# Layer 1's attention in a four-layer gated block: three product banks, sums on ScalarE, values on 64 rows, routing inside the loop

## The diff under test

- Layer 1's products go round a ring of three banks (`bank_p0`, `bank_p1`, `bank_t1`), which the routing's small products share; all transposes go through `bank_t0`.
- ScalarE squares each head by itself with its accumulator as the sum; it takes the exponentials of each head straight from the scores with the negated maximum as bias, and sums them the same way. VectorE's sums and its subtraction go. The score scale moves into `gcol`.
- The value product contracts over the 64 rows that count, from row tiles loaded two deep; layer 3's `masked_attention` does the same with the old tiles.
- `routing` holds the steps of one tile; layer 1's loop runs them one to two tiles behind. `moe_part` becomes `route_part` (layers 0 and 2) and `expert_part`. There are two DRAM scratches, used by turns, and both are cleared.
- In `expert_part` GpSimd issues the stores of the finished blocks; SyncE only loads.

```diff
+        scratch = [nc.dram_tensor(f"expert_rows_{n}", (SCRATCH_BLOCKS * P, DIM), F32, kind="Internal").ap() for n in range(2)]
...
+                for one in scratch:
+                    act.dma_start(one.rearrange("(p r) d -> p (r d)", p=P).rearrange("p (a b) -> p a b", b=ZEROS),
...
+        def routing(layer, key, nw, xn_r, xT_r):
...
+            def dve_stats(dve, i):
+                sts, mv = small(i, 0, 6), small(i, 6, 2)
+                dve.bn_stats(sts, x[:, i, :]).then_inc(sem(stats), 1)
...
+            def dve_apply(dve, i):
...
+                dve.tensor_scalar(xn_r[:, i % XR, :], x[:, i, :], mv[:, 0:1], rs, ALU.subtract, ALU.mult)\
...
+            def pe_turn(pe, i, bank):
+                pe.wait_ge(sem(applied), at(applied, i, 1))
+                for k in range(KC):
+                    mm = pe.transpose(bank[:, k * P:(k + 1) * P], xn_r[:, i % XR, k * P:(k + 1) * P], ident[:, :])
...
+            def pe_logits(pe, i, bank):
...
+                for k in range(KC):
+                    mm = pe.matmul(bank[:, 0:EXPERTS], xT_r[:, i % 2, k, :], wr[:, k, :], start=(k == 0), stop=(k == KC - 1))
...
+            def pe_rank(pe, i, bank):
+                pe.wait_ge(sem(chosen), at(chosen, i, 1))
+                pe.matmul(bank[:, 0:EXPERTS], earlier[:, :], small(i, 64, EXPERTS), start=True, stop=False)
+                return pe.matmul(bank[:, 0:EXPERTS], ones[:, :], carried[:, i, :], start=False, stop=True).then_inc(sem(ranked), 1)
...
+            def pool_scatter(pool, i, n):
+                pool.wait_ge(sem(slotted), at(slotted, i, 1))
+                pool.indirect_dma_start(scratch[layer % 2], bass.IndirectOffsetOnAxis(slots_i[:, n, i:i + 1].bitcast(U32), 0),
+                                        xn_r[:, i % XR, :], None).then_inc(scattered[i % XR], 16)
...
+                @block.gpsimd
+                def _(pool):
                     def store_rows(j):
-                        sp.wait_ge(sem(kept), at(kept, j, 1))
-                        r = sp.value_load(block_row[0:1, j:j + 1], min_val=0, max_val=SCRATCH_BLOCKS - 1)
-                        sp.dma_start(scratch_blocks[r], rows_out[:, j % RING, :]).then_inc(rows_stored[j % RING], 16)
...
+                        pool.dma_start(scratch_blocks[layer % 2][r], rows_out[:, j % RING, :]).then_inc(rows_stored[j % RING], 16)
...
+            turn_bank = bank_t[0]
+            ring = [bank_p[0], bank_p[1], bank_t[1]]
+
+            def job_bank(k):
+                return ring[job_no[k] % 3]
...
                     def turn(i, j):
-                        pe.wait_ge(sem(normed), at(normed, i, j + 1))
-                        if j >= 2:
-                            pe.wait_ge(sem(qkT), at(qkT, i, j - 1))
+                        pe.wait_ge(sem(job_free), at(job_free, 0, job_no["qk", i, j] + 1))
+                        turn_free_for(("qk", i, j))
                         for h in range(4):
...
+                    def values(i, g):
...
+                        for b in range(2):
+                            for a in range(2):
+                                half = slice(a * SEQ, (a + 1) * SEQ)
+                                mm = pe.matmul(values_bank(g, a)[:, b * 256:(b + 1) * 256], c_rows[i % 2][half, b, :],
+                                               PT[half, g, :, b * SEQ:(b + 1) * SEQ], start=True, stop=True)
...
+                        project(i, 4)
                         turn(i, 2)
-                        project(i, 4)
...
                         turn(i, 3)
+                        if i >= 2:
+                            route_rank(i - 2)
                         project(i, 5)
...
                         score(i, 0)
...
+                        project(i, 6)
                         turn(i, 4)
-                        project(i, 6)
                         turn(i, 5)
+                        if back:
+                            sum_heads(i - 1, 3)
                         project(i, 7)
...
+                        if i + 1 < TILES:
+                            turn_x(i + 1)
+                        turn_probs(i, 0)
+                        if back:
+                            route_turn(i - 1)
                         turn(i, 6)
-                        turn_probs(i, 0)
                         turn(i, 7)
...
+                        values(i, 0)
                         score(i, 1)
...
                     def square(i, j):
...
-                        act.activation(stage[:, j % 2, :], bank_p[j % 2][:, :], ACT.Square).then_inc(sem(sq), 1)
...
+                        for h in range(4):
+                            ins = act.activation(stage[:, j % 2, h * P:(h + 1) * P], bank[:, h * P:(h + 1) * P], ACT.Square,
+                                                 accum_out=ssq[:, 4 * j + h:4 * j + h + 1])
...
                     def exps(i, g):
-                        act.wait_ge(sem(sub), at(sub, i, g + 1))
-                        act.activation(E[:, g, :, :], E[:, g, :, :], ACT.Exp, scale=score_scale).then_inc(sem(ex), 1)
+                        act.wait_ge(sem(smx), at(smx, i, g + 1))
+                        for h in range(8):
+                            ins = act.activation(E[:, g, h, :], bank_s[g][:, h * SEQ:(h + 1) * SEQ], ACT.Exp,
+                                                 bias=smax[:, g, 0, h:h + 1], accum_out=ssum[:, g, 0, h:h + 1])
...
                         for a, c in enumerate((c_even, c_odd)):
-                            mm = pe.matmul(banks_o[n][:, a * 256:(a + 1) * 256], c[:, b, :],
-                                           PT[:, g, :, b * SEQ:(b + 1) * SEQ], start=True, stop=True)
+                            half = slice(a * SEQ, (a + 1) * SEQ)
+                            mm = pe.matmul(banks_o[2 * g + a][:, b * 256:(b + 1) * 256], c[half, b, :],
+                                           PT[half, g, :, b * SEQ:(b + 1) * SEQ], start=True, stop=True)
...
+            if layer != 1:
+                route_part(layer, key, w_count[key])
+            expert_part(layer, key, hid)
```

More of the change, by code:

```diff
@@ L32 @@
 DRAWN = 4
+XR = 4
 LISTING = 14
@@ L91, in block_ends @@
             for one in in_use:
-                one[2] += n * one[1]
+                one[2] += (n if one[3] is None else one[3]) * one[1]
             del in_use[:]
@@ L114, in flamingo_kernel @@
         block_no = sb("block_no", [1, NB])
-        scratch = nc.dram_tensor("expert_rows", (SCRATCH_BLOCKS * P, DIM), F32, kind="Internal").ap()
-        scratch_blocks = scratch.rearrange("(r p) d -> r p d", p=P)
+        scratch = [nc.dram_tensor(f"expert_rows_{n}", (SCRATCH_BLOCKS * P, DIM), F32, kind="Internal").ap() for n in range(2)]
+        scratch_blocks = [one.rearrange("(r p) d -> r p d", p=P) for one in scratch]
         small = {
@@ L411, in route_signals, with route_part @@
                         place=S("place_steps", 2), slots=S("slots_ready", 1), weights=S("gate_weights", 2))
[L413 to L419, removed]
+        def route_part(layer, key, nw):
             wr = router[:, layer, :, :]
@@ new lines, in list_blocks, with step, by_expert @@
+        def list_blocks(dve, layer):
+            steps = [0]
+            def step(ins):
+                steps[0] += 1
+                ins.then_inc(listed, 1)
+                dve.wait_ge(listed, LISTING * layer + steps[0])
+            def by_expert(ap, n):
+                return ap.unsqueeze(1).broadcast_to([1, n, EXPERTS])
+            dve.wait_ge(totals, layer + 1)
+            step(dve.tensor_tensor(b_count, bank_y[0:1, 0:EXPERTS], carried[0:1, 0, :], ALU.subtract))
+            step(dve.tensor_tensor(b_cmp[:, :, 0:TILES], b_count.unsqueeze(2).broadcast_to([1, EXPERTS, TILES]),
+                                   tile_rows[0:1, :].unsqueeze(1).broadcast_to([1, EXPERTS, TILES]), ALU.is_gt))
+            step(dve.tensor_reduce(b_num, b_cmp[:, :, 0:TILES], AX, ALU.add))
+            step(dve.tensor_tensor(b_tri, by_expert(b_num, EXPERTS), upto[0:1, :, :], ALU.mult))
+            step(dve.tensor_reduce(b_end, b_tri, AX, ALU.add))
+            step(dve.tensor_scalar(b_skip, b_num, -1.0, float(TILES), ALU.mult, ALU.add))
+            step(dve.tensor_tensor(b_past, block_no[0:1, :].unsqueeze(2).broadcast_to([1, NB, EXPERTS]),
+                                   by_expert(b_end, NB), ALU.is_ge))
+            step(dve.tensor_reduce(b_exp, b_past, AX, ALU.add))
+            step(dve.tensor_tensor(b_past, b_past, by_expert(b_skip, NB), ALU.mult))
+            step(dve.tensor_reduce(b_row, b_past, AX, ALU.add))
+            step(dve.tensor_tensor(b_row, b_row, block_no[0:1, :], ALU.add))
+            step(dve.tensor_scalar(b_exp, b_exp, float(EXPERTS - 1), None, ALU.min))
+            step(dve.tensor_copy(block_row[0:1, :], b_row))
+            step(dve.tensor_copy(block_exp[0:1, :], b_exp))
@@ L630, in moe_part, with expert_part @@
+        def expert_part(layer, key, hid):
+            chunks = -(-hid // P)
+            wgu = [view(ffn_w, k * EXPERTS * 2 * hid, EXPERTS, 2 * hid) for k in range(KC)]
```

(189 more changed lines are left out.)

418 lines of the change are left out of this document (228 added, 190 removed).

## The program it belongs to

```python
def _L1_xattn_ref(hidden_states, encoder_hidden_states, Wq, Wk, Wv, Wo, gq, gk):
    ...
    q = rmsnorm(q, gq)
    k = rmsnorm(k, gk)
    scores = jnp.einsum('bqhd,bkhd->bhqk', q, k) * scale
    attn = jax.nn.softmax(scores, axis=-1)
    out = jnp.einsum('bhqk,bkhd->bqhd', attn, v)
    ...
    return out @ Wo
...
x = x + jnp.tanh(g_xattn[1]) * _L1_xattn_ref(_layernorm(x, axis=-1), ctx_1024, ...)
x = x + jnp.tanh(g_ffn[1]) * _L1_ffn_ref(_layernorm(x, axis=-1), ...)
```

## The kernel as it stood

| what | value |
|---|---|
| median of three runs | 2168.83 us (2168.03 to 2169.87) |
| profiled execution, its time and its span | 2170.22 us, 2168.5 us |
| layer 1's attention loop, 490 to 1014 us | 524 us; busy TensorE 475.4, VectorE 340.8, ScalarE 198.7, GpSimd 196.3 us |
| the same, 600 to 730.9 us | 130.9 us; busy TensorE 120.5, VectorE 88.6, ScalarE 50.4, GpSimd 53.0 us, granted clock 1.00 |
| layer 1's routing, 1014 to 1045 us | busy TensorE 23.1, VectorE 21.5 us, granted clock 0.58 |
| layer 1's routing, 1045 to 1090 us | busy TensorE 14.4, GpSimd 20.8 us, granted clock 0.57 |
| clearing of the scratch at the start | one transfer of 17,280 KB, 46.7 us to landing |

### Its profile

The page is one execution under the profiler, slowest core; times in us unless marked ns, Lnnn a source line. Parts: engine busy times, 40 slices in busy tenths (PEclk is TensorE's granted clock), DMA queues, the critical chain, the costliest instruction groups (busy, mean ns, idle before and its releaser), DMA issues. The chain is left out here.

```text
span 2168.5 us, 32499 instructions
## 1 busy us (share of the span) xinstructions
PE 1760.0 (81%) x11092; PEld 1254.3 (58%) x11092; DVE 1315.1 (61%) x3022; ACT 653.7 (30%) x1452; POOL 670.7 (31%) x770
## 2 busy tenths in 40 slices
PE   3888874877999999998399477777659889999986
PEld 2445544654666565666365244444536689999975
DVE  1788874345666666666333589988623465565653
ACT  1334330333343334332033233333113322222211
POOL 2566546014343433332500345443420111100000
PEclk9888875898999999999599688888579999999986
DMA  9200014333000000000222400000422210000001
GB/s 367 91 4 6 4 40 155 110 102 95 18 12 15 18 18 12 6 7 20 93 89 82 151 19 18 14 19 2 143 85 88 71 31 24 25 22 13 11 3 39
DMA packets 101364, 116.34 MB, mean 54 GB/s; under 512 B 19402, under 2 KB 92500, under 8 KB 99156
## 3 DMA queue, kind: packets, MB, share of 16 engines
q1 hardware_dynamic: 88192, 70.99, 10.6%
q0 software_dynamic: 9216, 25.18, 3.6%
q10 hardware_dynamic: 3796, 18.09, 2.1%
HBM read 66.51 MB, written 47.71 MB: 53 GB/s over the span
## 5 line engine op out<-in xcount | busy, mean ns | idle before, releaser
L791 POOL DMA_INDIRECT drawn_rows<-expert_rows,slots_i x96 | 93.7, 976 | 383.6 <-DMA expert_rows<-qk_all 224.7
L1696 PE MATMUL bank_s<-qk_all,o_all 128*64 128x512 f32 x384 | 146.7, 900 | 70.9 <-DVE E L1948 51.2
L759 DVE SCALAR_TENSOR_TENSOR E<-E,bank_p 128x128 f32<-128x128 f32 (+2 forms) x117 | 40.9, 349 | 243.6 <-ACT E L727 243.6
L678 PE MATMUL bank_p<-ffn_w,E 128*128 x468 | 175.1, 498 | 4.9 <-DVE qn L764 3.5
L1636 POOL TENSOR_TENSOR qk_all<-o_all,head_mask 128x512 f32<-128x512 f32 (+1 forms) x64 | 112.9, 1784 | 132.9 <-ACT o_all L1800 98.1
L1202 POOL TENSOR_TENSOR rnorm<-ssq_e,minus_half 128x4 f32<-128x4 f32 x128 | 133.0, 1039 | 10.0
L1214 DVE TENSOR_REDUCE ssq<-stage 128x4 f32<-128x512 f32 x128 | 87.8, 686 | 64.9 <-ACT stage L1143 57.0
L1028 PE MATMUL bank_p<-attn_w,xcT 128*128 128x512 f32 x256 | 123.9, 607 | 0.6 <-ACT xcT L1136 0.6
L1345 PE MATMUL bank_p<-xcT,attn_w 128*128 128x128 f32 x1024 | 123.0, 279 | 1.2 <-ACT xcT L1421 1.2
L1345 PEld LDWEIGHTS bank_p<-xcT,attn_w 128*128 128x128 f32 x1024 | 119.5, 194 | 3.6 <-ACT xcT L1421 1.8
L213 POOL TENSOR_TENSOR var<-mv,ln_eps 128x1 f32<-128x1 f32 x64 | 17.5, 273 | 335.2 <-DVE mv L195 335.1
(11 more groups left out here) (328 smaller groups left out, 4001.6 us busy)
## 6 DMA issues: line engine op xcount, KB each, us to landing
expert_rows<-ffn_w ACTq DMA_DIRECT2D x1, 17280.0 KB, 46.7
PT<-expert_rows SPq DMA_DIRECT2D x117, 128.0 KB, 2.0
expert_rows<-qk_all SPq DMA_DIRECT2D x117, 128.0 KB, 1.7
c_tok<-in_ctx_dram SPq DMA_DIRECT2D x64, 64.0 KB, 1.9
attn_w<-in_L_xattn_Wq_dram SPq DMA_DIRECT2D x2, 2048.0 KB, 8.1
attn_w<-in_L_xattn_Wo_dram SPq DMA_DIRECT2D x2, 2048.0 KB, 15.2
ffn_w<-in_L_ffn_Wd_dram SPq DMA_DIRECT2D x3, 1024.0 KB, 11.9
ffn_w<-in_L_ffn_wi_dram SPq DMA_DIRECT2D x4, 512.0 KB, 27.5
```

The lines of the kernel that those rows point to most:

```text
L678: mm = pe.matmul(bank_p[j % 2][:, 0:2 * hid], rowsT[:, j % 2, k, :], wgu[k][:, e, :], start=(k == 0), stop=(k == KC - 1))
L791: pool.indirect_dma_start(drawn_rows[:, i % DRAWN, n, :], None, scratch, bass.IndirectOffsetOnAxis(slots_i[:, i // GROUP, n, i % GROUP:i % ...
L1696: mm = pe.matmul(bank_s[g % 2][rows, :], qkT_n[:, f, rows], kb[:, f, b, h0:h0 + 8, :], start=True, stop=True)
```

## Timing with the edit

Run time went up by 6.2%.

The changed kernel takes 2301.99 us, median of four runs (2299.58 to 2306.74), against 2169.07 us for the kernel before: a ratio of 1.0616, 95% interval 1.0597 to 1.0634. The profiled execution has a span of 2305.0 us against 2168.5, so 136.5 us are to be found. Start times of the first and last instructions of each part give this table.

The account below looks back on a forecast made before the run. The prediction took TensorE to set the pace in layer 1's attention. Its terms, -47 (routing) - 27 (layer 3) - 13 (layer 1's loop) + 5 (clearing and stores) = -82 us, gave 2087 us, range 2035 to 2130 us.

Parts of the forecast that it names:

- the routing matmuls (about 1.3 us per tile): Layer 1's attention loop: routing matmuls moved into it nearly eat the value products' saving of about 1.8 us per tile.
- I expect 31 us per tile: Layer 1's attention loop: 31 us per tile against 31.8, minus 13 us, with several transpose pairs waiting for a ScalarE copy.
- The strongest way to slower: Layer 1's loop serialised to 38 us per tile, value-product halves not overlapping; then about 2230 us; slower given 0.06.
- The second clearing and the stores cost about 5 us: Clearing a second scratch and moving stores to GpSimd's queue: together about 5 us added.
- Minus 27 us: Layer 3's attention: value products on 64 rows run side by side, saving about 1.8 us per tile over 16 tiles.
- Minus 47 us: Between layer 1's last add and first expert matmul: 64 us falls to 17 us, only the last tile's routing left.

## Review

### Why the prediction was wrong

The prediction was 2087 us, faster; the kernel takes 2302 us. The main cause is layer 1's attention loop, which grew from 523.6 to 677.0 us where about 510 (minus 13, at 31 us per tile) was expected, and in it the routing steps: with the routing taken out of the loop, put back behind it, and nothing else changed, the loop fell to 551.2 us and the kernel to 2224.6 us. The routing then takes its time behind the loop again, so the kernel gains less than the loop. It is still slower than the kernel before; the second clearing of a scratch, still in it, cost 43 us when it was added alone.

- **The step that failed: "the routing matmuls (about 1.3 us per tile)" as the routing's whole price in the loop.** The 126 us that it costs there are 7.9 us per tile (126 / 16). TensorE works through its list in order, so every routing step that it reaches too early stops it: its transpose waits 2.15 us for VectorE, the next transpose 0.56 us until ScalarE has emptied the bank, and a product 1.45 us because the logits took a place in the ring of three. TensorE was busy 64 us less and waiting 62 us less with the routing out. The routing's own matmuls were busy for 26 us of the loop, 1.6 us per tile, so their size was nearly right; the rest of the 64 goes with the granted clock, 0.97 instead of 0.89. Behind the waits at a tile's end scores that take 1.15 us at full clock took 1.98 us, and 1.64 us with the routing out.
- **"I expect 31 us per tile", with "several pairs" of transposes waiting for a copy: the waits were seen, their price was not.** Transposes written directly behind each other through one bank pay 1.37, 1.37 and 0.78 us. With two transpose banks and two product banks, and the routing still in the loop, the loop fell by 70 us to 606.8. On top of the routing taken out, the same edit left it at 551.2 us. So the banks and the routing share one chain, and their costs must not be added.
- **The strongest way to slower, that ScalarE's short instructions and the single transpose bank serialise the loop to 38 us per tile and the two halves of the value products do not overlap, was right in part.** A slow loop was the way, 42.2 us per tile, and the bank had a share in it. But undoing ScalarE's short instructions did not help: with whole-bank squares and exponentials put back and VectorE summing again, the kernel took 2385.43 us, 83 more. That the halves would not overlap did not happen. The routing inside the loop, the main cause, was not part of this way.
- **"The second clearing and the stores cost about 5 us" was mis-sized.** Added alone to the kernel before, the second clearing cost 43 us (2211.0 against 2168.0): SyncE's queue stood 63.85 us on weight loads instead of 31.34, and TensorE waited 37.98 us for the context rows behind them instead of 3.48. The Trainium skill, "DMA: Bandwidth & Descriptors", section "Issuing engines are not separate DMA queues", says that transfers started by different engines run on the same 16 DMA engines; the trace agrees, since ScalarE issued the clearing and SyncE's loads stood, with the DMA engines full until 100 us instead of 60. Layer 0's experts became 15.6 us shorter; loads and stores no longer share a queue there, but that was not run alone, and layers 1 and 2 gained nothing.
- **"Minus 27 us" in layer 3 was an overlap gained and then largely lost.** The sixteen value products of a tile take about 2.0 us instead of 3.5, some 24 us in 16 tiles, but the loop fell by 6.7 us only. The sum over heads behind them now waits for VectorE's copies, 10.5 us in the loop, where that wait was absent before, and each sum is itself longer, 7.42 us instead of 7.07. The Trainium skill, "TensorE: Matmul & The Clock Gate", section "The mechanism" of Part 3, says that matmuls on different row groups of the array overlap; the trace agrees, with starts 0.01 us apart.
- **"Minus 47 us" for the routing behind the loop was right:** 64.0 us became 19.6, minus 44.4.

What stays open: with the routing out, two transpose banks and two product banks, a tile still takes 34.4 us (551.2 / 16), more than the 32.7 of the kernel before (523.6 / 16), though the value products are shorter. The changed order of the steps and the split sums are both still in it; they were not told apart there. How much of the routing's 126 us hangs on each of its steps is open too: moving its transpose behind the tile's last two gave back 32 us, the other steps were not moved one at a time.

### What to carry to other kernels

Filling idle time in a loop with work from a later stage is not paid for by its busy time alone: here 26 us of routing matmuls cost the loop 126 us, by the waits in front of the routing's steps and by the lower clock behind them. Before moving such a step, write down when its input is ready in the target loop and place it behind that moment, in a bank that the main chain does not need next. When two costs lie on one chain, undo each alone and both together before crediting either.

### What was not expected of the hardware

Each ScalarE instruction with an accumulator shows a second one behind it, which reads the accumulator. In ScalarE's timeline of the changed kernel, for the exponentials of one head and the squares of one head:

```profile
802.35 0.31 ACT L1353 ACTIVATE E<-bank_s,smax 128x64 f32<-128x64 f32 x1 [3.87 <-DVE smax L1472]
802.56 0.19 ACT L1353 ACTIVATION_READ_ACCUMULATOR E<-bank_s,smax 128x1 f32 x1
802.65 0.30 ACT L1353 ACTIVATE E<-bank_s,smax 128x64 f32<-128x64 f32 x1
...
804.67 0.32 ACT L1337 ACTIVATE stage<-bank_p 128x128 f32<-128x128 f32 x1
...
804.92 0.32 ACT L1337 ACTIVATE stage<-bank_p 128x128 f32<-128x128 f32 x1
```

One head of 64 columns takes 0.30 us from start to start (802.65 - 802.35), one of 128 columns 0.25 us (804.92 - 804.67): the heads with half the columns are not cheaper here. The two are different functions, an exponential with a bias and a square, so this does not compare sizes alone. Eight heads of exponentials take some 2.3 us in this way, where one instruction over all eight took 0.63 us in the kernel before.

The other surprise was that one more large transfer, issued early and needed late, held up another queue at the start of the kernel: added alone, it made SyncE's four weight loads stand 63.85 us instead of 31.34, and a small load behind them kept TensorE waiting 37.98 us instead of 3.48.
